# Ranking a graph's edges by groups of eight tiles

**Profile.** The page is one execution under the profiler, slowest core; times in us unless marked ns, Lnnn a source line. Parts: engine busy times, 40 slices in busy tenths (PEclk is TensorE's granted clock), DMA queues, the critical chain, the costliest instruction groups (busy, mean ns, idle before and its releaser), DMA issues. The chain is left out here.

```text
span 7114.8 us, 149846 instructions
## 1 busy us (share of the span) xinstructions
PE 5173.2 (73%) x32451; PEld 3937.1 (55%) x32452; DVE 4239.3 (60%) x13220; ACT 1284.3 (18%) x4102; POOL 3672.5 (52%) x3283
## 2 busy tenths in 40 slices
PE   6589888888888888888002767888886667659696
PEld 4434555555555555555001767877776556558494
DVE  7878766666666666666892336666665455541313
ACT  0013343343333333433000000000000000000101
POOL 0025677777777777777005007677777777700000
PEclk6569877778777777777555885555555555569898
DMA  0001222222222222222762743333222222247190
GB/s 22 0 8 38 41 42 63 43 43 42 62 44 41 43 54 52 43 41 47 227 237 55 295 174 72 73 64 67 55 61 52 51 51 55 49 180 281 73 379 10
DMA packets 577880, 592.09 MB, mean 83 GB/s; under 512 B 355596, under 2 KB 513028, under 8 KB 548437
## 3 DMA queue, kind: packets, MB, share of 16 engines
q1 hardware_dynamic: 467188, 453.78, 20.2%
q0 software_dynamic: 104512, 84.56, 8.0%
q10 hardware_dynamic: 6118, 53.08, 2.2%
HBM read 424.29 MB, written 165.14 MB: 83 GB/s over the span
## 5 line engine op out<-in xcount | busy, mean ns | idle before, releaser
L385 POOL DMA_INDIRECT sorted_rows<-rows,place_i x1600 | 2092.9, 1308 | 1015.5 <-issue 604.7
L1374 POOL DMA_INDIRECT gathered_rows<-feature_table,dst_rows x1568 | 1479.4, 944 | 898.4 <-issue 464.2
L549 PE MATMUL part<-high,low 125*128 x3612 | 1403.8, 527 | 79.0 <-DVE high L425 76.3
L1408 DVE TENSOR_SCALAR hot_src<-iota_block,src_rows,w_rows 128x64 f32<-128x64 f32 x1952 | 537.6, 337 | 670.5 <-PE ps_agg L1439 601.1
L1450 PE MATMUL block_total<-attr_rows,block_hot 125*128 x4160 | 900.1, 418 | 19.7 <-DVE block_hot L1417 17.3
L1450 PEld LDWEIGHTS block_total<-attr_rows,block_hot 125*128 125x128 f32 x4160 | 891.1, 333 | 26.1 <-issue 26.1
L1439 PE MATMUL ps_agg<-gathered_rows,hot_src 128*64 x3904 | 569.3, 327 | 458.5 <-POOLq L1379 244.2
L425 DVE TENSOR_TENSOR high<-iota_g,window_keys 125x1568 f16 x903 | 875.9, 970 | 4.8
L549 PEld LDWEIGHTS part<-high,low 125*128 x3612 | 433.4, 120 | 640.0 <-issue 569.2
L1439 PEld LDWEIGHTS ps_agg<-gathered_rows,hot_src 128*64 128x64 f32 x3904 | 482.4, 207 | 536.0 <-issue 536.0
L537 PE MATMUL count_rows<-counts,lo_rows_f 128*125 128x49 f32 x3200 | 721.3, 314 | 0.0
(11 more groups left out here) (344 smaller groups left out, 5766.7 us busy)
## 6 DMA issues: line engine op xcount, KB each, us to landing
piece_round<-slabs SPq DMA_DIRECT2D x140, 1120.0 KB, 5.7
slabs<-slab SPq DMA_DIRECT2D x20, 3920.0 KB, 18.1
piece_conv<-slabs SPq DMA_DIRECT2D x70, 1120.0 KB, 5.2
attr_rows<-in_edge_attr_dram SPq DMA_DIRECT2D x260, 250.0 KB
scanned<-scan_out ACTq DMA_DIRECT2D x10, 4480.0 KB
sorted_rows<-rows,place_i POOLq DMA_INDIRECT x1600
gathered_rows<-feature_table,dst_rows POOLq DMA_INDIRECT x1568
attr<-in_edge_attr_dram SPq DMA_DIRECT2D x200, 125.0 KB
```

What stands on the lines that cost most here:

```text
L385: pool.indirect_dma_start(sorted_rows[:, :], bass.IndirectOffsetOnAxis(ap=place_i[:, h, u:u + 1], axis=0), rows[:, h, u, :], None).then_in ...
L549: last = nc.tensor.matmul(out, low[:, bass.DynSlice(slot * (P * WGRP) + k, P, WGRP)], high[:, bass.DynSlice(slot * (WGRP * KEYW) + k, KEYW ...
L1374: pool.indirect_dma_start(got[:, (k * GT + j) * D:(k * GT + j + 1) * D], None, table[:, :], bass.IndirectOffsetOnAxis(ap=g["dst_rows"][:, ...
L1408: nc.vector.tensor_scalar(hot_src[j][:, :], iota_b[:, w * SW:(w + 1) * SW], g["src_rows"][:, bass.ds(t + j, 1)], g["w_rows"][:, bass.ds(t ...
```

**Timings so far.**

| | before |
|---|---|
| median of three runs | 7120.78 us (7111.27 to 7133.74) |
| profiled execution | 7116.62 us |
| its span | 7114.8 us |
| busy: PE, PEld | 73%, 55% |
| busy: DVE, ACT, POOL | 60%, 18%, 52% |
| scatters of the ranking (L385) | 1,600, from 434.2 to 3385.5 us |

**Computes.**

```python
# layer 0: by source
seg_sum = segment_sum(edge_attr_32, src);  seg_max = segment_max(edge_attr_32, src)
h = concat([seg_sum, seg_max, seg_sum / max(cnt, 1), u[batch]])
x = x + (relu(h @ W1 + b1) @ W2 + b2)
# layer 1: convolution
summed = segment_sum((x * rsqrt(deg_s))[src], dst)           # then mean, norm, @ W + b
# layer 2: weighted
agg = segment_sum(where(src != dst, edge_weight, 0) * x[dst], src)
# layer 3: two gated rounds
a = segment_sum(concat([hv[dst], hv[src], edge_attr_64]) @ w_msg[t].T + b_msg[t], dst)
hv = gru_cell(a, hv)
# before each layer: layernorm and relu
```

**Patch.** The edges are laid out as 1,562 full columns of 128 and one of 64, in 196 groups of eight columns. Per group, one matmul per tile adds its one-hots to all later tiles' running counts, ScalarE scales the counts by 1/8 into fp16, and three fp16 matmuls per tile look them up (the base of the counts is kept as a high and a low part). The comparison subtracts its mask on TensorE and is clipped by ScalarE. VectorE picks the places of eight tiles by a product and a reduction. Attributes are loaded straight into the rows to be scattered (four buffers), by transfers of 128 bytes a piece. GpSimd's loop is written out in full and waits for the scatters of the group before the present one. A slab is one block of 128 destinations (16 windows), two in memory on the chip, 49 in all (50 before); there are 784 windows (800 before). The windows' tiles are visited four at a time in two slots, as they were. `sum_over_sources` reads whole blocks into four buffers. Cut to its core; added blank lines are left out.

```diff
-NWIN = 800
+NWIN = HI * P // W
 WGRP = 4
-SLAB_W = 40
-NSLAB = NWIN // SLAB_W
-SLAB = SLAB_W * W
-SPAN = 2 * SLAB
-NPAD = NWIN * W
-NB = NPAD // P
+SLOTS = 2
+NB = HI
+BW = P // W
 HGRP = 16
 TPAD = NT + WGRP
-RU = 16
-RG = RU // 2
-WT = NWIN * RU // NT
+RG = 8
 QUAD = 4
-NG = NT // RG
+RJ = E // P
+RTAIL = E - RJ * P
+RT = RJ + 1
+NG = -(-RT // RG)
+RPAD = (NG + 2) * RG
+GB = NG // HI
+WT = NWIN // NG
+CARRY = 1024.0
+RSCALE = 1.0 / 8
...
+            def group(i, h):
+                n = i * GB + h
+                sp.wait_ge(rows_free, n + 1)
+                sp.dma_start(rows[:, h, :, 0:DA], attrs[:, bass.ds(n * (RG * DA), RG * DA)]
+                             .rearrange("p (j c) -> p j c", c=DA)).then_inc(attr_in[h], 16)
...
-            with pool.Fori(0, NG // 2) as i:
-                for h in range(2):
-                    pool.wait_ge(places_ready, 2 * i + h + 1)
-                    pool.wait_ge(rows_ready, 2 * i + h + 3)
-                    pool.sem_inc(pool_turns, 1)
-                    for u in range(RG):
-                        pool.indirect_dma_start(sorted_rows[:, :],
-                                                bass.IndirectOffsetOnAxis(ap=place_i[:, h, u:u + 1], axis=0),
-                                                rows[:, h, u, :], None).then_inc(scattered[h], 16)
-            for h in range(2):
-                pool.wait_ge(scattered[h], ALL * NG // 2)
+            sent = [0] * GB
+            pool.sem_inc(rows_free, GB)
+            for n in range(NG):
+                h = n % GB
+                pool.wait_ge(places_ready, n + 1)
+                pool.wait_ge(rows_ready, n + 1)
+                for u in range(min(RG, RT - n * RG)):
+                    last = P if n * RG + u < RJ else RTAIL
+                    pool.indirect_dma_start(sorted_rows[:, :],
+                                            bass.IndirectOffsetOnAxis(ap=place_i[0:last, h, u:u + 1], axis=0),
+                                            rows[0:last, h, u, :], None).then_inc(scattered[h], 16)
+                    sent[h] += 16
+                if n:
+                    pool.wait_ge(scattered[(n - 1) % GB], sent[(n - 1) % GB])
+                    pool.sem_inc(rows_free, 1)
+            pool.wait_ge(scattered[(NG - 1) % GB], sent[(NG - 1) % GB])
...
+            def one_hot(n, h):
+                keys = slice(None), bass.ds(n * RG, RG)
+                nc.vector.tensor_tensor(oh_lo[:, h], g["iota_rg"][:, :, :],
+                                        g["lo"][keys].unsqueeze(1).broadcast_to([P, P, RG]), ALU.is_equal)
+                nc.vector.tensor_tensor(oh_hi[:, h], g["iota"][:, 0:HI].unsqueeze(1).broadcast_to([P, RG, HI]),
+                                        g["hi"][keys].unsqueeze(2).broadcast_to([P, RG, HI]), ALU.is_equal
+                                        ).then_inc(oh_ready, 1)
+            def move_base(n, h):
+                total = running[:, RG, :]
+                dve.wait_ge(below_ready, n + 1)
+                dve.wait_ge(count_rows_ready, n + 1)
+                nc.vector.tensor_scalar(carry[:, :], total, CARRY, CARRY * RSCALE, ALU.is_ge, ALU.mult
+                                        ).then_inc(base_step, 1)
+                dve.wait_ge(base_step, n + 1)
+                nc.vector.tensor_tensor(base_hi[:, 1 - h, :], base_hi[:, h, :], carry[:, :], ALU.add)
+                nc.vector.scalar_tensor_tensor(base_lo[:, 1 - h, :], carry[:, :], -1.0 / RSCALE, total, ALU.mult,
+                                               ALU.add).then_inc(base_ready, 1)
+            def pick(n, h, q):
+                dve.wait_ge(count_rows_ready, n + 2)
+                nc.vector.tensor_tensor(picked[:, :, :], count_rows[:, :, :], oh_hi[:, h], ALU.mult
+                                        ).then_inc(picked_ready, 1)
+                dve.wait_ge(picked_ready, n + 2)
+                nc.vector.tensor_reduce(place[:, :], picked[:, :, :], AX_X, ALU.add).then_inc(placed, 1)
+                dve.wait_ge(placed, n + 1)
+                dve.wait_ge(rows_free, n + 1)
+                nc.vector.tensor_tensor(place_i[:, q, :], place[:, :], eights[:, :], ALU.mult
+                                        ).then_inc(places_ready, 1)
...
+            with dve.Fori(0, HI) as i:
+                for q in range(GB):
+                    n, h = i * GB + q, q % 2
+                    before, offset = load_ranges(nc, g["win_table"], DVE, n * WT, WT, MOST)
+                    window(n, 0, before, offset)
+                    move_base(n, h)
+                    window(n, 1, before, offset)
+                    pick(n, h, q)
+                    one_hot(n + 2, h)
+                    window(n, 2, before, offset)
+                    window(n, 3, before, offset)
...
+            def turn_lo(n, h, first=False):
                 act.wait_ge(turned_ready, n + 1)
+                if not first:
+                    act.wait_ge(count_rows_ready, n)
+                nc.scalar.copy(lo_rows[:, h], turned[:, :, :]).then_inc(lo_rows_ready, 1)
+            def mask(n, h):
+                act.wait_ge(same_ready, n + 1)
+                for q in range(2):
+                    last = nc.scalar.activation(earlier[:, h, q * QUAD:(q + 1) * QUAD, :], same[q][:, :, :], ACT.Relu,
+                                                scale=RSCALE)
+                last.then_inc(earlier_ready, 1)
+            def take_counts(n, h):
+                act.wait_ge(running_ready, n + 1)
+                nc.scalar.activation(below_counts[:, h], running[:, 0:RG, :], ACT.Copy, scale=RSCALE
+                                     ).then_inc(below_ready, 1)
+            def window(i, q, j, before):
+                k = q * WT + j
+                act.wait_ge(used, before[j + 1] + SLOTS)
+                nc.scalar.copy(slab[:, bass.ds(i & 1, 1), :, k * W:(k + 1) * W].rearrange("p a h c -> p (a h) c"),
+                               part[j % 2][:, :, :]).then_inc(copied, 1)
...
+                act.wait_ge(stored, i * 16 + 16)
+                act.wait_ge(copied, i * BW + BW + 2)
+                act.dma_start(slabs[bass.ds(i, 1), :, :].rearrange("a p c -> p (a c)"),
+                              slab[:, bass.ds(i & 1, 1), :, :].rearrange("p a h c -> p (a h c)")).then_inc(stored, 16)
+            act.wait_ge(stored, HI * 16 + 16)
...
+            def turn(n, h, first=False):
                 pe.wait_ge(oh_ready, n + 1)
+                if not first:
+                    pe.wait_ge(lo_rows_ready, n)
+                for u in range(RG):
+                    last = nc.tensor.transpose(turned[:, u, :], oh_lo[:, h, :, u], g["identh"][:, :])
+                last.then_inc(turned_ready, 1)
+            def compare(n, h, first=False):
+                pe.wait_ge(lo_rows_ready, n + 1)
+                if not first:
+                    pe.wait_ge(earlier_ready, n)
                 for q in range(2):
+                    nc.tensor.matmul(same[q][:, :, :], g["identh"][:, :],
+                                     g["not_below"][:, :].unsqueeze(1).broadcast_to([P, QUAD, P]), start=True, stop=True)
                     for u in range(QUAD):
+                        x = lo_rows[:, h, q * QUAD + u, :]
+                        last = nc.tensor.matmul(same[q][:, u, :], x, x, start=False, stop=True, skip_group_check=True)
+                last.then_inc(same_ready, 1)
+            def run(n, h, first=False):
+                pe.wait_ge(base_ready, n + 1)
+                if not first:
+                    pe.wait_ge(below_ready, n)
+                nc.tensor.matmul(running[:, :, :], g["identh"][:, :],
+                                 base_lo[:, h, :].unsqueeze(1).broadcast_to([P, RG + 1, HI]), start=True, stop=True)
+                for u in range(RG):
+                    last = nc.tensor.matmul(running[:, u + 1:RG + 1, :], oh_lo[:, h, :, u],
+                                            oh_hi[:, h, u, :].unsqueeze(1).broadcast_to([P, RG - u, HI]),
+                                            start=False, stop=True, skip_group_check=True)
+                last.then_inc(running_ready, 1)
+            def look_up(n, h):
+                pe.wait_ge(below_ready, n + 1)
+                pe.wait_ge(earlier_ready, n + 1)
+                pe.wait_ge(picked_ready, n + 1)
+                for u in range(RG):
+                    out = count_rows[:, u, :]
+                    nc.tensor.matmul(out, lo_rows[:, h, u, :], below_counts[:, h, u, :], start=True, stop=False)
+                    nc.tensor.matmul(out, lo_rows[:, h, u, :], base_hi[:, h, :], start=False, stop=False)
+                    last = nc.tensor.matmul(out, earlier[:, h, u, :], oh_hi[:, h, u, :], start=False, stop=True)
+                last.then_inc(count_rows_ready, 1)
...
+                    look_up(n, h)
+                    window(n, 0, before)
+                    turn(n + 1, 1 - h)
+                    window(n, 1, before)
+                    compare(n + 1, 1 - h)
+                    window(n, 2, before)
```

(189 more changed lines are left out.)

228 lines of the change are left out of this document (61 added, 167 removed).

**Predicted.** GpSimd was to bind the ranking stage mostly, near 13 us a group: 2,545 us for 196 groups, 320 us saved. With some 10 us from the slab sums, 7,115 us became 6,790, range 6,690 to 6,940 (8 in 10).

**After the run.** The kernel now needs 9.2% less time.

The kernel after takes 6468.52 us (median of eight runs, 6462.08 to 6470.75), where the kernel before took 7123.26 us in the same eight rounds: a ratio of 0.908, 95% interval 0.907 to 0.9089.

| stretch | before, us | after, us | difference |
|---|---|---|---|
| start to the first scatter | 434.2 | 393.8 | -40.4 |
| first to last scatter: the ranking stage | 2951.3 | 2373.7 | -577.6 |
| to the first matmul of the convolution's slab sum | 577.5 | 573.3 | -4.2 |
| that slab sum | 220.2 | 207.2 | -13.0 |
| to the first matmul of the gated layer's slab sums | 2151.9 | 2154.7 | +2.8 |

The account below looks back on a forecast made before the run.

Parts of the forecast that it names:

- The floor: Ranking stage: no scatter gets shorter, so 1,563 scatters at 1.585 us take 2,477 us, 388 us less at most.
- GpSimd as the bound after the change: Ranking stage: GpSimd binds mostly, near 13 us a group; 196 groups take 2,545 us, 320 us saved.
- GpSimd as the bound before it: Old ranking stage, steady part: GpSimd 88% committed, 1,770 of 2,000 us; the change attacks the 233 us of waits.
- this wait: Ranking stage: GpSimd's wait of 129.4 us for ScalarE's rows should go, with attributes landing in place behind four buffers.
- TensorE's 12.0 to 14.7 us a group: Ranking stage: TensorE's estimated work per group of eight tiles after the change, against GpSimd's 12.7 us.
- The 24 look-ups of a group: Ranking stage, TensorE: 24 small matmuls at no more than 0.08 us each, 1.9 us a group.
- The strongest way to the other side: Ranking stage: TensorE at low clock with new waits takes 15.2 us a group, 2,980 us; whole near 7,230 us.
- The slab sums: Sums over slabs, outside the ranking stage: one block in fifty less, some 10 us saved.

**Why the prediction was half right.**

**The floor.** The prediction took GpSimd's cost per scatter from the old trace, 1.303 us and 0.281 us of issue, said that nothing in the change shortens a scatter, and so allowed the stage 388 us of gain at most. This is the step that failed. The diff lays the edges out over 128 partitions in place of 125, and that alone takes a scatter's least time from 1.18 to about 0.95 us and its mean from 1.30 to 1.11: the old stage, with GpSimd's loop as it was, showed these same times when its scatters were padded to 128 rows. It is the main cause of the result being twice the forecast, 655 us less where some 330 were forecast: when the new stage was done a second time with 125 rows a scatter, all else the same, it spanned 2697.9 us and not 2377.2, so about 321 of the 578 us that the stage gained hang on the three rows. The warning was in the old trace: the gathers of a later layer, of 128 rows, took 944 ns on the same engine. The Trainium skill's page DMA: Bandwidth & Descriptors (section "Why a DMA increments its semaphore by 16 and not by 1") would have pointed there: a transfer is spread over the largest number of DMA engines up to 16 that divides the outer dimension on both of its sides; it names 16 for 128 partitions, and by the rule 125 go to 5. The order of GpSimd's times, 2.54 us for 127 rows, 1.31 for 124, 1.18 for 125 and 0.99 or less for 126, 120, 112, 96 and 64, agrees with it.

**GpSimd as the bound after the change.** The forecast was that GpSimd would mostly bind, near 13 us a group. It does: in the steady part of the new stage it waits for 13 of 1,500 us, though with half of its scatters left out a group still takes 10.8 us, only 0.53 us less than with all. With 125 rows a group took 13.2 us, close to the forecast; the whole stage then gained 253 us where the forecast had 320. Some 40 of these 67 us are the 13.2 us in place of the forecast's 12.98. The rest lies in the first groups, which the forecast priced like the others: with some 38 tiles visited a group in place of 16 they are held by the other engines, and the first fifteen take about 20 us each in the old stage and in the new one alike.

**GpSimd as the bound before it.** The prediction read 88% of GpSimd committed and treated its remaining waits as what the change would remove. That reading was too kind to it. With half of the scatters left out the old stage still took 14.23 us a group, against 14.32, so the other engines set the pace by themselves. The forecast survived this, since the change also shortens their chain, to 10.8 us when half of the scatters are left out of the new stage.

One of those waits was more than GpSimd's. In the old kernel SyncE stores a part of the slab once in ten groups and waits for it to land before it loads the next attributes; ScalarE, which copies the attributes, waits for them, and the whole loop stops behind it. One such stop in the trace before (start, duration, in brackets the idle time ahead of it and what ended it):

```profile
1103.92 0.41 ACT L492 COPY rows<-attr 125x256 f32<-125x256 f32 x1 [11.13 <-DMA attr<-in_edge_attr_dram]
1104.98 0.29 PE L532 MATMUL running<-oh_hi,oh_lo 125*128 125x49 bf16 x1 [9.74 <-ACT counts L485]
1105.36 1.19 POOL L385 DMA_INDIRECT sorted_rows<-rows,place_i  x1 [11.12 <-ACT rows L493]
1105.84 0.24 DVE L406 CUSTOM_DVE_ANT_0 picked<-count_rows,oh_hi 125x49 bf16<-125x49 f32 x1 [8.71 <-PE count_rows L538]
```

There are 19 of them in the old stage, 172.8 us by ScalarE's waits. In the new stage the store goes out from ScalarE's queue, the attributes land behind four buffers, and GpSimd waits 2.1 us for ScalarE's rows in 1,500. So the prediction was right that this wait would go, and up to 173 of the 253 us that the stage gains with 125 rows may be these stops; no run tried this alone.

**TensorE's 12.0 to 14.7 us a group.** Too high. The 24 look-ups of a group were put at 1.9 us, by the 0.08 us of a comparison in the old trace, and start within 0.60 us; with half of the scatters left out a group takes 10.8 us with all waits of TensorE in it. The sizes came from rows at a granted clock of 0.79, and it rose to 0.95. The strongest way to the other side, TensorE at a low clock and 15.2 us a group, did not come.

**The rest.** The slab sums were put at some 10 us, for one block less in fifty; they gained 13.0 us in the convolution and 22.9 us in the gated layer with its update. About half of that was not in the forecast: TensorE's waits for ScalarE's copies of the sums, 7.0 and 13.8 us, are gone, while its waits for data stayed (47.5 and 33.7 us before, 49.3 and 37.3 after). The 40.4 us before the first scatter were not in the sum. Of these 13.2 us come before the first histogram matmul: VectorE waits for its first load until 15.1 and not 29.1 us. That load is laid out as before, and those beside it are now laid over 128 partitions; the cause was not tested.

**What to carry to other kernels.**

When a change alters a tile's number of partitions, price every GpSimd transfer of the tile anew, and look in the trace for the same instruction at the new size before calling its cost a floor. An engine that is 88% busy need not be the bound: leave half of its work out in a second pass, and see whether the stage moves. A cheaper transfer can be worth little until the chain beside it is faster: scatters of 128 rows gave some 40 us in the old kernel (with an extra copy in its loop that the padding needs) and 321 in the new one.

**What the runs showed of the hardware.**

In these runs the time that GpSimd spends on one indirect scatter of rows of 140 bytes follows how the number of rows divides, not how large it is. Undisturbed scatters took 2.54 us for 127 rows, 1.31 for 124, 1.18 for 125, 0.98 for 126, 0.99 for 120, 0.93 for 112, 0.91 for 96, 0.90 for 64, and 0.95 to 0.98 for 128, each followed by 0.30 us of issue. Writing the loop out did not change the time at 128 rows: the rolled loop had the same mean of 1.111 us.

TensorE's granted clock in the steady part of the stage, a mean of stretches at its two levels of 1.2 and 2.4 GHz, was 0.97 of the full clock in the new stage with half of the scatters (TensorE busy for 90% of the time), 0.95 in the kernel after (87%) and 0.88 with 125 rows (78%). In the old stage it was 0.79 (85%), and 0.62 (83%) with one more VectorE copy in the loop: two stretches of nearly the same busy share, and different clocks. What made them differ was not isolated.
